# Sampled exponentials as a complex product of two 16-step tables made once, second stationary product on ScalarE

**Profiler page.** How to read it: one execution, slowest core, us unless ns; L and a number is a source line. 1 busy time by engine, 2 the same in 40 slices (tenths; PEclk the granted TensorE clock), 3 DMA queues, 4 the chain that set the end, 5 groups by cost and what they waited for, 6 DMA issues and landing times.

```text
span 2246.1 us, 32902 instructions
## 1 busy us (share of the span) xinstructions
PE 1949.2 (87%) x10642; PEld 1129.2 (50%) x10642; DVE 1935.8 (86%) x3752; ACT 782.1 (35%) x1061; POOL 990.7 (44%) x987
## 2 busy tenths in 40 slices
PE   0544553799999999999999999999999999999998
PEld 0433442355555555555555555555555555555554
DVE  7999994888888888888888888888888888888884
ACT  5566663322333333333333223323333333233221
POOL 2555542444444444444444444444444444444431
PEclk9777776799999999999999999999999999999999
DMA  6244466555555555555555555555555555555542
GB/s 256 69 141 142 142 169 229 193 178 185 180 180 185 187 187 187 187 185 176 179 181 179 184 182 180 182 183 183 181 187 187 187 187 187 180 184 187 183 154 75
DMA packets 120583, 396.89 MB, mean 177 GB/s; under 512 B 12272, under 2 KB 12656, under 8 KB 120432
## 3 DMA queue, kind: packets, MB, share of 16 engines
q1 hardware_dynamic: 74480, 228.82, 28.3%
q0 software_dynamic: 46080, 167.79, 23.2%
HBM read 262.35 MB, written 134.22 MB: 177 GB/s over the span
## 4 chain that ended last, share of the span: by engine, by line
DVE 32%; PE 24%; DVEq 13%; issue 7%; POOL 4%; ACT 3%; DMA 2%; POOLq 0%; ACTq 0%
DVE x L1005 13%; PE acc L1082 8%; PE hps L1075 6%; PE fe L1099 3%; PE acc L1090 3%; DVEq L1007 3%; PE tr L1113 3%; DVE st L910 2%; POOL pw L804 2%; DVE x L934 2%; DVEq L912 2%; DVE foT L974 2%; DVEq L1048 2%; DVEq L941 2%; DMA gb<-k_twice,idx 2%
## 5 line engine op out<-in xcount | busy, mean ns | idle before, releaser
L1082 PE MATMUL acc<-w,xT 128*128 128x512 f16 x3072 | 693.8, 379 | 0.0
L1005 DVE SCALAR_TENSOR_TENSOR x<-gb,wfac,x 128x1024 f32<-128x1024 f32 x320 | 525.5, 1642 | 23.9 <-DMA gb<-k_twice,idx 9.9
L1082 PEld LDWEIGHTS acc<-w,xT 128*128 128x128 f16 x3072 | 301.1, 99 | 319.9
L786 POOL DMA_INDIRECT gb<-k_twice,idx x320 | 309.2, 966 | 154.2 <-issue 154.2
L1075 PE MATMUL hps<-d,xT 128*128 128x512 f16 x1536 | 345.5, 382 | 10.3 <-DVE xT L1045 10.3
L1090 PE MATMUL acc<-u,hT 128*128 128x512 f16 x1536 | 352.2, 379 | 1.0 <-DVE u L1018 1.0
L578 PE MATMUL ps_k<-wav,wp 128*128 128x256 f32 x512 | 149.7, 463 | 158.4 <-ACT kst L498 109.6
L1075 PEld LDWEIGHTS hps<-d,xT 128*128 128x128 f16 x1536 | 145.7, 98 | 205.7 <-DVE xT L1045 34.5
L1090 PEld LDWEIGHTS acc<-u,hT 128*128 128x128 f16 x1536 | 150.0, 98 | 155.5 <-issue 1.3
L578 PEld LDWEIGHTS ps_k<-wav,wp 128*128 128x128 f32 x512 | 120.7, 239 | 187.1 <-ACT kst L498 114.4
L882 ACT ACTIVATE x2n<-x,n 128x1024 f32<-128x1024 f32 x64 | 79.4, 1241 | 383.8 <-POOL n L816 383.8
(11 more groups left out here) (173 smaller groups left out, 2843.1 us busy)
## 6 DMA issues: line engine op xcount, KB each, us to landing
k_twice<-kt SPq DMA_DIRECT2D x128, 512.0 KB, 3.5
k_rows<-kst SPq DMA_DIRECT2D x64, 512.0 KB, 6.2
kt<-k_rows SPq DMA_DIRECT2D x64, 512.0 KB, 3.2
kb<-k_rows SPq DMA_DIRECT2D x64, 512.0 KB, 6.4
out<-x SPq DMA_DIRECT2D x64, 512.0 KB
gb<-k_twice,idx POOLq DMA_INDIRECT x320, 7.1
wf<-in_w_org SPq DMA_DIRECT2D x1, 4096.0 KB, 14.1
half<-in_w_org SPq DMA_DIRECT2D x2, 2048.0 KB, 17.7
```

The costliest lines, as they stand in the source:

```text
L786: G.indirect_dma_start(gb[:, s], None, twice[(u + 1) % 2], bass.IndirectOffsetOnAxis(ap=idx[:, s:s + 1], axis=0)).then_inc(gathered[s], 16)
L1005: last = stt(x2[:, t], gb[:, s], wf[:, t, s:s + 1], x2[:, t], ALU.mult, ALU.add)
L1082: m = mm(acc[:, o], x[:, a, c], w16[:, b, c, o * 512:(o + 1) * 512], start=c == 0 and (a, b) == (0, 0), stop=False, skip_group_check=True)
```

**Timings so far.**

| what | us |
|---|---|
| median of 3 runs (lowest, highest) | 2247.89 (2247.04, 2249.88) |
| span of the profiled execution | 2246.1 |
| tables, up to the first instruction of the generation | 36.6 |
| generation, up to the tower's first load of its result | 314.6 |
| busy in the span: TensorE | 1949.2 |
| VectorE | 1935.8 |
| GpSimd | 990.7 |
| ScalarE | 782.1 |
| TensorE's product in the generation (L578) | 149.7 |

**Computes.**

```python
def _L0_tok_ref(log_dt, Lambda, W, L):      # H, N, L = 128, 64, 1024; W is (64, 128, 64) complex
    Lam = Lambda[:, 0] + 1j * Lambda[:, 1]
    dt = jnp.exp(log_dt)
    dt_Lambda = dt[:, None, 0] * Lambda[None, :, 0] + 1j * (dt[:, None, 1] * Lambda[None, :, 1])
    pos = jnp.arange(L)
    gt0 = (Lam.real > 0)
    P_max = dt_Lambda * (gt0 * (L - 1))
    dt_Lambda_neg = dt_Lambda * (1 - 2 * gt0)
    num = jnp.exp(dt_Lambda_neg) - 1
    den = jnp.exp(dt_Lambda_neg * L) - 1
    Wc = Wc * num * _reciprocal(den * Lam, EPS)
    P = dt_Lambda[..., None] * pos - P_max[..., None]
    K = jnp.einsum('chn,hnl->chl', Wc, jnp.exp(P))
    return K.real
h = _L0_tok_ref(...)
h = h + _L0_attn_ref(_layernorm(h))
h = h + _L0_ffn_ref(_layernorm(h), ...)
```

**Modification.** The 256 samples of an exponential are taken as 16 x 16: exp(z(16j + i)) = exp(16jz) exp(iz). `tables` makes the real or imaginary parts of both factors for all 128 rows h, 16 steps each (`coarse`, `fine`). In `generate` VectorE forms `wav` as the sum of two products of these tables, with both operands broadcast. ScalarE makes `pr` with 32 scaled copies of 64 columns per block, GpSimd has no work there, and the stores of a block are issued one block after it instead of two. VectorE makes all four parts of `wp` in one instruction. The slots of `wp` hold parts 0, 2, 1, 3, so that the two of one product lie side by side. In `tables` the weights are loaded once and not twice: the first half goes straight to `half`, `up` goes to the buffer of the second half after two sums of squares. The first coefficients are loaded in `tables`. The removed lines of VectorE's part of `generate` stand in the print above and are left out here.

```diff
+            s1 = sbe("s1", [P, H, PARTS])
+            s2 = sbe("s2", [P, H, PARTS])
+            coarse = [sbe(f"coarse{i}", [P, H, FINE]) for i in range(2)]
+            fine = [sbe(f"fine{i}", [P, H, FINE]) for i in range(2)]
+            wa = sbe("wa", [P, 2, HB, N])
+            wb = sbe("wb", [P, 2, HB, N])
+            side = sbe("side", [P, SHIFT + PARTS])
...
-        wf = sb("wf", [P, IC, L])
+        wf = sb("wf", [P, WH, L])
         df = sb("df", [P, IC, ER])
-        uf = sb("uf", [P, RC, L])
...
+            for u in range(2):
+                for w_s, src in ((wa, wre), (wb, wim)):
+                    sp.dma_start(w_s[:, u], src[:, u * HB:(u + 1) * HB, :]).then_inc(waves_loaded[u], 16)
...
-            sp.dma_start(wf[:, :, :], w_chunks).then_inc(w_loaded, 16)
+            sp.dma_start(wf[:, :, :], w_chunks[:, WH:IC]).then_inc(w_loaded, 16)
+            sp.dma_start(half[:, :, :], w_chunks[:, 0:WH]).then_inc(half_loaded, 16)
...
-            sp.dma_start(half[:, :, :], w_chunks[:, 0:WH]).then_inc(half_loaded, 16)
+            sp.wait_ge(sums_ready, 2)
+            sp.dma_start(wf[:, :, :], up.rearrange("(c p) o -> p c o", p=P)).then_inc(up_loaded, 16)
...
+            for k, step in enumerate((FINE, 1)):
+                nc.gpsimd.iota(steps[:, k], [[step, FINE]], base=0, channel_multiplier=0,
+                               allow_small_or_imprecise_dtypes=True).then_inc(steps_made, 1)
...
+            pool.wait_ge(steps_ready, 1)
+            pool.wait_ge(z_ready, 1)
+            for k in range(2):
+                nc.gpsimd.tensor_tensor(cyc[k][:, :, :], turns[:, :].unsqueeze(2).broadcast_to([P, H, FINE]),
+                                        steps[:, k].unsqueeze(1).broadcast_to([P, H, FINE]), ALU.mult)\
+                    .then_inc(cyc_ready, 1)
+            pool.wait_ge(waves_ready, 4)
+            for t in fine:
+                nc.gpsimd.tensor_tensor(t[:, :, :], t[:, :, :], amp[1], ALU.mult).then_inc(fine_done, 1)
...
+            act.wait_ge(z_ready, 1)
+            act.wait_ge(steps_ready, 1)
+            for k in range(2):
+                for i in range(FINE):
+                    last = nc.scalar.activation(amp[k][:, :, i], zr[:, :], ACT.Exp, scale=steps[:, k, i:i + 1])
+                last.then_inc(waves_ready, 1)
...
+            act.wait_ge(fills_ready, 3)
+            for k in range(2):
+                act.wait_ge(frac_ready, k + 1)
+                nc.scalar.activation(cyc[k][:, :, :], cyc[k][:, :, :], ACT.Sin, scale=TURN)
+                nc.scalar.activation(away[k][:, :, :], away[k][:, :, :], ACT.Sin, scale=-TURN, bias=quarter[:, :])\
+                    .then_inc(waves_ready, 1)
...
+            for k, (dst, src, arrived) in enumerate(((flat_w, flat_w, w_loaded), (flat_w, flat_half, half_loaded),
+                                                     (flat_d, flat_d, down_loaded), (flat_w, flat_w, up_loaded))):
                 act.wait_ge(arrived, 16)
-                nc.scalar.activation(flat, flat, ACT.Square, accum_out=sums[:, k:k + 1]).then_inc(sums_ready, 1)
+                if k == 1:
+                    act.wait_ge(sums_ready, 1)
+                nc.scalar.activation(dst, src, ACT.Square, accum_out=sums[:, k:k + 1]).then_inc(sums_ready, 1)
...
+            for k in range(2):
+                ts(steps[:, k], steps[:, k], power[:, k:k + 1], None, ALU.add)
+            dve.drain().then_inc(steps_ready, 1)
...
+            for k in range(2):
+                phase = side[:, PHASE:PHASE + 1]
+                dve.wait_ge(cyc_ready, k + 1)
+                if k == 0:
+                    ts(turned, cyc[0][:, :, :], ROUND, -ROUND, ALU.add, ALU.add)
+                    dve.drain()
+                    V.tensor_tensor(cyc[0][:, :, :], cyc[0][:, :, :], turned, ALU.subtract)
+                else:
+                    ts(turned, cyc[1][:, :, :], phase, ROUND, ALU.add, ALU.add)
+                    dve.drain()
+                    ts(turned, turned, -ROUND, None, ALU.add)
+                    dve.drain()
+                    V.scalar_tensor_tensor(cyc[1][:, :, :], cyc[1][:, :, :], phase, turned, ALU.add, ALU.subtract)
+                dve.drain()
+                ts(away[k][:, :, :].bitcast(I32), cyc[k][:, :, :].bitcast(I32), 0x7FFFFFFF, None, ALU.bitwise_and)
+                dve.drain().then_inc(frac_ready, 1)
...
+            by_slot1, by_slot2 = (t[:, :, :].rearrange("p h k -> p k h") for t in (s1, s2))
...
+            dve.wait_ge(waves_ready, 3)
+            for t in coarse:
+                V.tensor_tensor(t[:, :, :], t[:, :, :], amp[0], ALU.mult)
...
+        pr = sb("pr", [P, 2, HB, PARTS, N])
+        wp = sb("wp", [P, 2, HB, PARTS, N])
+        s2b = sb("s2b", [P, 2, HB, PARTS])
         wav = sb("wav", [P, 2, HB, PART])
+        cross = sb("cross", [P, HB, PART])
...
+            load_next(0, 0)
+            load_next(0, 1)
+            store(0, 0, 0)
             with sp.Fori(1, NB // 2 - 1) as r:
                 for u in range(2):
                     load_next(r, u)
-                    store(r, u, -2)
-            for b in range(NB - 4, NB):
+                    store(r, u, -1)
+            for b in range(NB - 3, NB):
                 store(b // 2, b % 2, 0)
...
-        @block.gpsimd
-        def _(pool):
-            def body(r, u):
-                upto(pool, wp_ready, r, u, -1)
-                pool.wait_ge(w_loaded[u], 32 * (r + 1) if isinstance(r, int) else r * 32 + 32)
-                for a in range(PARTS):
-                    nc.gpsimd.tensor_tensor(pr[:, :, a % 2, a // 2], wb[:, u], factor(s2, r, u, a), ALU.mult)\
-                        .then_inc(pr_ready, 1)
-                upto(pool, whole_ready, r, u, 0)
-                nc.gpsimd.tensor_tensor(ang[:, u], ang[:, u], whole[:, :, :], ALU.subtract).then_inc(part_ready, 1)
-            blocks(pool, body)
...
             def body(r, u):
                 upto(act, par_ready, r, u, 0)
-                upto(act, wave_ready, r, u, -2)
+                act.wait_ge(w_loaded[u], 32 * (r + 1) if isinstance(r, int) else r * 32 + 32)
+                upto(act, wp_ready, r, u, -2)
                 for j in range(HB):
-                    last = nc.scalar.activation(amp[:, u, j], pos[:, :], ACT.Exp, scale=zrb[:, u, j:j + 1])
-                last.then_inc(exp_done, 1)
-                if has(r, u, -2):
-                    copies(r, u, -2)
-                upto(act, part_ready, r, u, 0)
-                nc.scalar.activation(ang[:, u], ang[:, u], ACT.Sin, scale=TURN).then_inc(sin_done, 1)
+                    for k in range(PARTS):
+                        last = nc.scalar.activation(pr[:, u, j, k], wb[:, u, j], ACT.Copy, scale=s2b[:, u, j, k:k + 1])
+                last.then_inc(pr_ready, 1)
+                if has(r, u, -1):
+                    copies(r, u, -1)
             blocks(act, body)
...
+            def parameters(r, u):
+                V.tensor_copy(s2b[:, u], s2[:, rows_of(r, u), :]).then_inc(par_ready, 1)
+            def body(r, u):
+                rows = rows_of(r, u)
+                parameters(r, u)
                 dve.drain()
+                upto(dve, k_done, r, u, -2, 2)
+                x = [t[:, rows, :].unsqueeze(3).broadcast_to([P, HB, FINE, FINE]) for t in coarse]
+                y = [t[:, rows, :].unsqueeze(2).broadcast_to([P, HB, FINE, FINE]) for t in fine]
+                V.tensor_tensor(wav[:, u].rearrange("p h (j i) -> p h j i", i=FINE), x[0], y[0], ALU.mult)
+                V.tensor_tensor(cross[:, :, :].rearrange("p h (j i) -> p h j i", i=FINE), x[1], y[1], ALU.mult)
                 dve.wait_ge(w_loaded[u], 32 * (r + 1) if isinstance(r, int) else r * 32 + 32)
+                V.tensor_tensor(wp[:, u], wa[:, u].unsqueeze(2).broadcast_to([P, HB, PARTS, N]),
+                                s1[:, rows, :].unsqueeze(3).broadcast_to([P, HB, PARTS, N]), ALU.mult)
                 dve.drain()
+                V.tensor_tensor(wav[:, u], wav[:, u], cross[:, :, :], ALU.add).then_inc(wave_ready, 1)
+                upto(dve, pr_ready, r, u, 0)
+                V.tensor_tensor(wp[:, u], wp[:, u], pr[:, u], ALU.add).then_inc(wp_ready, 1)
             blocks(dve, body)
...
-                                                wp[:, u, j, q].rearrange("p a c -> p (a c)"), wav[:, u, j],
+                                                wp[:, u, j, 2 * q:2 * q + 2].rearrange("p a c -> p (a c)"), wav[:, u, j],
```

More of the change, by code:

```diff
@@ L46 @@
 PART = L // PARTS
+FINE = 16
 E, R, KEY = 8, 64, 128
@@ L68, with part_of_slot @@
 GROW, SIGN, PHASE, SHIFT = range(4)
+def part_of_slot(k):
+    return 2 * (k % 2) + k // 2
 def split16(a):
@@ L110, in vit_tower, with sbe @@
         scale = sb("scale", [P, 4])
[L111 to L116, removed]
         half = sb("half", [P, WH, L])
         half_loaded = ctx.enter_context(nc.semaphore("half_loaded"))
-        tables(nc, locals())
-        generate(nc, locals())
+        with ExitStack() as early:
+            def sbe(name, shape, dt=F32):
```

(132 more changed lines are left out.)

1 line of the change is left out of this document (removed).

**Effect.** The edit saved 3.5% of the run time.

The changed kernel takes 2171.93 us (median of 4 runs, 2169.25 to 2172.68), beside 2248.89 us for the kernel before in the same series: a ratio of 0.9653, 95% interval 0.9640 to 0.9667. That is 77 us less. The span of the profiled execution falls from 2246.1 to 2167.4 us.

| stage | before, us | after, us | difference |
|---|---|---|---|
| tables, to the first instruction of the generation | 36.6 | 65.9 | +29.3 |
| generation, to the tower's first load | 314.6 | 208.8 | -105.8 |
| tower | 1894.9 | 1892.7 | -2.2 |

What follows compares the result with a forecast made beforehand. VectorE was taken to set the generation's pace, nearly tied with ScalarE after the change. From 2247.9 us, a 98 us gain in the generation and 16 us given back in the tables made 2166 us, 2143 to 2190 in eight cases of ten.

Steps and rivals of the forecast that it cites:

- VectorE sets the pace: Generation: VectorE was taken as the limit, about 18.5 us per block of eight rows before the change.
- its 1744 ns for 512 columns is inflated by GpSimd: VectorE's group at L551: 2048 columns take 2.29 us while GpSimd idles, read as the two engines slowing each other.
- a block then costs VectorE 11.9 us and ScalarE 10.5 to 12 us: Generation: VectorE's five operations of 2048 columns, small copy and drains, against ScalarE's 32 scaled copies and two evictions.
- 12.3 us with waits: Generation: forecast time per block, with some waiting between VectorE and ScalarE and the denser stores.
- The allowance for waits and stores: Generation: waiting between the two engines and denser stores, taking VectorE's 11.9 us per block to 12.3.
- the two ends of the stage: Generation: 12 us to the first stationary, and some 20 us for the last product, evictions and stores.
- 217: Whole generation: 12 us, 15 x 12.3 = 185 us and some 20 us, instead of 314.6, a gain near 98.
- the generation starts at 52 to 53 us: End of the tables: estimated start of the generation, instead of 36.6 us.
- 16 us given back by longer tables: Tables: more VectorE and ScalarE work, and the load of up behind two squares, cost 16 us.
- VectorE's new wide operations: Tables: VectorE gets about ten wide operations.
- The way to a slower kernel: Generation: ScalarE's short copies at 494 ns make 19.6 us per block, kernel near 2285 us; slower by over 0.2%: 0.03.
- the tower stays as it is: Tower, the stage after the generation: no change in its time was forecast.

**Why the prediction was nearly right, and where it was not.**

The main cause: in the generation GpSimd held up VectorE, the engine that sets its pace, by about 7 us in every block of 18.5, and the change takes GpSimd out of that stage. A block falls to about 11.9 us, the generation from 314.6 to 208.8 us. With GpSimd's two operations merely left out of the old kernel, its VectorE work fell from 18.5 to 11.3 us a block and the generation to 223.1 us, 91.5 of the 105.8 us. VectorE's own work did not become less by the change: 11.6 us a block after, 11.3 before when GpSimd is out of the way. The tables of exponentials pay because they need no removal of whole turns in the generation (GpSimd's subtraction) and free ScalarE of exponentials, sines and table loads, so that it has room for the second product. With the second product alone moved to ScalarE the kernel took 2257.4 us, slower than before by 0.4%; with it back on GpSimd in the changed kernel 2217.9 us.

- The forecast was 2166 us, the time 2171.9 us, within 2143 to 2190. That it came so near is partly luck: the generation came out 8 us shorter than forecast and the tables 13 us longer, and the two nearly cancelled.
- That VectorE sets the pace, and that its 1744 ns for 512 columns is inflated by GpSimd: right. With all of GpSimd's work on VectorE instead, the same operation took 685 ns and the kernel 2216.3 us, 1.45% less, though VectorE had more to do. The Trainium skill, page SBUF — State Buffer, section "Who interferes with whom", says that a VectorE instruction with two SBUF inputs and a GpSimd instruction that reads SBUF exclude each other for a whole instruction, and that one with a single input does so in its two-port modes. The traces agree: a 2.29 us product took 6.66 us when it started beside a 4.52 us subtraction, and the scaled angles, which have one tensor input, took 742 ns beside GpSimd and 410 without. That the angles ran in a two-port mode is not shown by any row.
- That a block then costs VectorE 11.9 us and ScalarE 10.5 to 12 us, nearly a tie, and 12.3 us with waits: the tie is right, at 11.6 and 11.5 us. With the second product of the two tables and its addition left out, 4.5 us less VectorE work per block, the generation became only 4 us shorter, and VectorE waited 71.9 us for ScalarE. The allowance for waits and stores was too large: a block took 11.9 us, which is 6 us less over 15 blocks, and the two ends of the stage were together 1.7 us shorter than forecast, so the generation came out at 208.8 us and not 217. VectorE waited 3.5 us for ScalarE in the whole stage, ScalarE 12.9 us for stores.
- That the generation starts at 52 to 53 us, with 16 us given back by longer tables: this is the step that failed. It started at 65.9 us, with 29.3 given back. VectorE's new wide operations were priced well (about ten forecast; nine took 15.3 us). The prediction gave the four wide products that GpSimd makes in the tables no cost for VectorE, though it had read such a cost from the generation. VectorE stood behind them in four small operations: two took 7.33 us together, the others 4.74 and 4.59 us, in place of 1.2 us in all. That is 15.5 us, more than the 13 missed. With these four products on VectorE the generation started at 59.4 us and the kernel took 2165.8 us.
- The way to a slower kernel, ScalarE's short copies at 494 ns each, did not occur. That figure is a mean of overlapping instructions; eight of those took 3.30 us, and 32 of the new copies 7.74 us. The Trainium skill, page ScalarE: Activation LUTs, section "What ACT_TABLE_LOAD costs", gives a fixed cost per activation, 93 ns more for a pointer operand and an overlap of 93 ns between neighbours; worked out for 64 columns that is an estimate of 7.7 us for 32, and the trace agrees.
- That the tower stays as it is: right, 1892.7 us after 1894.9.

**What to carry to other kernels.**

Where VectorE sets the pace and both engines work on tensors in SBUF, as here, count GpSimd's elementwise time as VectorE's: an operation that VectorE does in 2.29 us cost it 4.3 us when GpSimd did it "beside" it (four products took 6.81 us in place of 2.50). Even with all of GpSimd's work of the generation put on VectorE, which was already the limit, the kernel took 2216.3 us, 31.7 less. Look for the same operation with and without GpSimd at work before you price a block, and apply what you find to every stage, the short ones at the start too. To move the work to a third engine, make room there first; here ScalarE had room for the second product only after the exponentials and sines had gone.

**What the runs showed of the hardware.**

- VectorE and GpSimd elementwise instructions alternated and did not overlap: with the second product back on GpSimd, its products of 512 columns took 2.94 us each beside VectorE's of 2048 columns, and VectorE's went from 2.29 to about 3.09 us.
- A small VectorE operation of 0.42 us took 4.74 us when it began behind a GpSimd product of 2048 columns.
- A VectorE product of 2048 columns took 2.29 us with both operands broadcast (one with step 0 innermost), the same as with none.
- TensorE's mean granted clock between 100 and 230 us, in shares of its upper level of 2.4 GHz (the lower is 1.2), rose from 0.72 before to 0.93 after, with TensorE busy 87.3 us of 130 in place of 65.4. It did not set the pace here: in the changed kernel TensorE waited 49.2 us of the 160 from 80 to 240 us for `wp`.
